# Graph network, ccorr stage: edge features transposed by the host, fp32 message product, combination on VectorE

## The edit

The host also passes the edge features transposed (`edge_t`), and the kernel loads them by columns, one transfer for each tile, in place of edge rows that TensorE turned. The fold of the edges reads them from SBUF. The spectra of nodes and edges have a PSUM tile each. The message product is one plain fp32 product, so that the high and low parts of the sums and of the weights are gone. The product of the spectra is laid out so that one VectorE operation of 1024 elements makes both sums (the sign has moved into `sigma`); GpSimd only gathers. The lags and the orders of the steps are new. For an unsorted edge list a block ahead of the stages gathers and turns the edge features; for a sorted one it is branched over.

```diff
+        with mem, nc.Block() as block:      # block for unsorted lists, every engine in this form
+            @block.tensor
+            def _(pe):
+                with pe.If(pe.value_load(unsorted[0:1, 0:1]) > 0):
...
 # GpSimd
-                def combine(w):
-                    s = w.slot(2)
-                    pool.wait_ge(b_prod, w.t + 1)
-                    need(pool, b_sc, (w.t - 1) * C)
-                    for m, sign in ((0, ALU.add), (1, ALU.subtract)):
-                        nc.gpsimd.tensor_tensor(out=z[:, s, m, :], in0=prod[:, s, 2 * m, :],
-                                                in1=prod[:, s, 2 * m + 1, :], op=sign).then_inc(b_z, 1)
-                    pipelined(pool, ET, [(6, combine), (0, lambda w: gather_nodes(w, 1))])
+                pipelined(pool, ET, [(0, gather_nodes)])
 # SyncE
-                    for j in range(J):
...
-                        sp.dma_start(es[0:n, w.slot(4), j, :], edge_attr[ds(at, n), :]).then_inc(b_es[w.slot(4)], 16)
+                        sp.dma_start(es[:, w.slot(4), :, 0:n], view[:, :, ds(w.t * TILE, n)]
+                                     ).then_inc(b_es[w.slot(4)], 16)
 # TensorE
-                def turn_e(w):
...
+                def dft(w, folded, taken, source, dest, done):
+                    pe.wait_ge(folded, w.t + 1)
+                    for m in range(2):
+                        need(pe, taken, w.t * 2 + m - 1)
+                        nc.tensor.matmul(dest[:, m, :], dft_sb[:, m, :], source[:, w.slot(2), m, :],
+                                         start=True, stop=True).then_inc(done, 1)
 
                 def dft_x(w):
+                    dft(w, b_xf, b_fxc, fold_x, ps_fx, b_fx)
 
                 def dft_e(w):
+                    dft(w, b_ef, b_fec, fold_e, ps_fe, b_fe)
 
                 def message(w):
-                    pe.wait_ge(b_zl, (w.t + 1) * C)
+                    pe.wait_ge(b_sc, (w.t + 1) * C)
                     for j in range(J):
-                        for k, (kw, kz) in enumerate(PRODUCTS):
-                            for c in range(C):
-                                mm = nc.tensor.matmul(ps_m[:, j, :], zp[kz][:, w.slot(2), c, j * P:(j + 1) * P],
-                                                      w_msg[kw][:, c, :], start=(k + c == 0),
-                                                      stop=(k == 2 and c == C - 1))
+                        for c in range(C):
+                            mm = nc.tensor.matmul(ps_m[:, j, :], zs[:, w.slot(2), c, j * P:(j + 1) * P],
+                                                  w_msg[:, c, :], start=(c == 0), stop=(c == C - 1))
-                pipelined(pe, ET, [(0, turn_x), (1, dft_x), (0, turn_e), (5, message), (1, dft_e)])
+                pipelined(pe, ET, [(0, turn_x), (0, dft_e), (1, dft_x), (4, message)])
 # ScalarE
-                def upper_of_e(w):
-                def high_sums(w):
...
-                pipelined(act, ET, [(0, upper_of_x), (1, spectrum_x), (0, upper_of_e), (4, high_sums), (2, load_keep), (5, copy_rows),
-                                    (1, spectrum_e), (6, store_rows)])
+                pipelined(act, ET, [(0, upper_of_x), (0, spectrum_e), (1, spectrum_x), (2, load_keep),
+                                    (4, copy_rows), (5, store_rows)])
 # VectorE
                 def fold_edges(w):
-                    fold(w, ps_e, b_eh, upper_e, fold_e, b_fe, b_ef)
+                    landed(dve, b_es, w)
+                    fold(w, es[:, w.slot(4), 0, :], es[:, w.slot(4), 1, :], fold_e, b_fe, b_ef)
 
                 def multiply(w):
                     s = w.slot(2)
...
-                    v.tensor_tensor(out=prod[:, s, 0, :], in0=fx[:, s, 0, :], in1=fe[:, s, 0, :], op=ALU.mult)
-                    v.tensor_tensor(out=prod[:, s, 1, :], in0=fx[:, s, 1, :], in1=fe[:, s, 1, :], op=ALU.mult)
-                    v.tensor_tensor(out=prod[:, s, 2, :], in0=fx[:, s, 1, :], in1=fe[:, s, 0, :], op=ALU.mult)
-                    v.scalar_tensor_tensor(out=prod[:, s, 3, :], in0=fx[:, s, 0, :], scalar=sig[:, 0:1],
-                                           in1=fe[:, s, 1, :], op0=ALU.mult, op1=ALU.mult).then_inc(b_prod, 1)
+                    v.tensor_tensor(out=prod[:, 0, 1, :], in0=fx[:, s, 1, :], in1=fe[:, s, 0, :], op=ALU.mult)
+                    v.scalar_tensor_tensor(out=prod[:, 1, 1, :], in0=fx[:, s, 0, :], scalar=sig[:, 0:1],
+                                           in1=fe[:, s, 1, :], op0=ALU.mult, op1=ALU.mult)
+                    v.tensor_tensor(out=prod[:, :, 0, :], in0=fx[:, s, :, :], in1=fe[:, s, :, :],
+                                    op=ALU.mult).then_inc(b_prod, 1)
+
+                def combine(w):
+                    dve.wait_ge(b_prod, w.t + 1)
+                    v.tensor_tensor(out=z[:, :, :], in0=prod[:, 0, :, :], in1=prod[:, 1, :, :],
+                                    op=ALU.add).then_inc(b_z, 1)
 
                 def running_sum(w):
                     landed(dve, b_kp, w)
-                    need(dve, b_zl, (w.t - 1) * C)
+                    need(dve, b_msg, w.t - 1)
+                    dve.wait_ge(b_z, w.t + 1)
...
-                def low_sums(w):
-                    for m in range(C):
-                        dve.wait_ge(b_zh, w.t * C + m + 1)
-                        low_part(zp[1][:, w.slot(2), m, :], zs[:, w.slot(2), m, :], zp[0][:, w.slot(2), m, :]
-                                 ).then_inc(b_zl, 1)
-
-                pipelined(dve, ET, [(5, low_sums), (4, running_sum), (0, fold_nodes), (0, fold_edges), (2, multiply)])
+                pipelined(dve, ET, [(2, multiply), (0, fold_edges), (2, combine), (0, fold_nodes), (2, running_sum)])
```

More of the change, by code:

```diff
@@ L75, in pipelined, with gnn_kernel @@
         straight(t)
-def gnn_kernel(nc, x, src, dst, edge_attr, theta_t, theta_b, phi_t, phi_b, w_loop, w_in, loop_rel2,
+def gnn_kernel(nc, x, src, dst, edge_attr, edge_t, theta_t, theta_b, phi_t, phi_b, w_loop, w_in, loop_rel2,
                w_bias, bn_gamma, bn_beta, identity, upper, dft, idft_t, sigma, out):
@@ L105, in gnn_kernel @@
     x1 = nc.dram_tensor("x1", (N, D), F32, kind="Internal").ap()
+    sorted_t = nc.dram_tensor("sorted_t", (D, EP), F32, kind="Internal").ap()
     h_t = nc.dram_tensor("h_t", (NT, P, C * TILE), F32, kind="Internal").ap()
@@ L151, in gnn_kernel @@
         dft_sb = sb("dft_sb", [P, 2, P], at=early)
-        w_msg = [sb(f"w_msg{k}", [P, C, D], F32R, at=early) for k in range(2)]
+        w_msg = sb("w_msg", [P, C, D], at=early)
         src_cols = sb("src_cols", [P, EC], I32, at=early)
@@ L443, in gnn_kernel, with _ @@
         small.close()
+        u_idx = sem("u_idx")
+        u_rows = sem("u_rows")
+        u_turned = sem("u_turned")
+        u_copied = sem("u_copied")
+        u_stored = sem("u_stored")
+        mem = ExitStack()
+        with mem, nc.Block() as block:
+            order_now = sb("order_now", [P, J], I32, at=mem)
+            edge_now = sb("edge_now", [P, J, D], at=mem)
+            edge_cols_t = sb("edge_cols_t", [P, C, TILE], at=mem)
+            ps_u = ps("ps_u", [P, C, TILE], mem)
+            @block.gpsimd
+            def _(pool):
+                with pool.If(pool.value_load(unsorted[0:1, 0:1]) > 0):
+                    b_edge = nc.gpsimd.to_reg(E - 1)
+                    with pool.Fori(0, ET) as t:
+                        nc.gpsimd.tensor_copy(out=order_now[:, :], in_=edge_cols[:, ds(t * J, J)]).then_inc(u_idx, 1)
+                        pool.wait_ge(u_idx, t + 1)
+                        pool.sem_inc(carrier, 1)
+                        for j in range(J):
+                            nc.gpsimd.indirect_dma_start(
+                                out=edge_now[:, j, :], out_offset=None, in_=edge_attr,
+                                in_offset=bass.IndirectOffsetOnAxis(ap=order_now[:, j:j + 1], axis=0),
+                                bounds_check=b_edge, oob_is_err=False).then_inc(u_rows, 16)
+                        pool.wait_ge(u_stored, (t + 1) * 16)
+                        pool.sem_inc(carrier, 1)
+            @block.tensor
+            def _(pe):
+                with pe.If(pe.value_load(unsorted[0:1, 0:1]) > 0):
+                    with pe.Fori(0, ET) as t:
+                        pe.wait_ge(u_rows, (t + 1) * (16 * J))
+                        for c in range(C):
+                            for j in range(J):
+                                last = nc.tensor.transpose(ps_u[:, c, j * P:(j + 1) * P],
+                                                           edge_now[:, j, c * P:(c + 1) * P], ident[:, :])
+                        last.then_inc(u_turned, 1)
+            @block.vector
+            def _(dve):
+                with dve.If(dve.value_load(unsorted[0:1, 0:1]) > 0):
+                    with dve.Fori(0, ET) as t:
+                        dve.wait_ge(u_turned, t + 1)
+                        nc.vector.tensor_copy(out=edge_cols_t[:, :, :], in_=ps_u[:, :, :]).then_inc(u_copied, 1)
+            @block.sync
+            def _(sp):
```

(133 more changed lines are left out.)

## The program it belongs to

```python
def ccorr(a, b):
    return irfft(conj(rfft(a)) * rfft(b), n=256)

# first layer
e = relu((x[dst] - x[src]) @ theta_w.T + theta_b + x[src] @ phi_w.T + phi_b)
m = segment_max(e, dst)
x = layernorm(x + where(isfinite(m), m, 0))
# second layer
loop_msg = ccorr(x, loop_rel) @ w_loop
msg = ccorr(x[src], edge_attr_256) @ w_in
agg = segment_sum(msg, dst) * deg ** -0.5
h = agg + w_bias + loop_msg
h = tanh((h - mean(h)) * rsqrt(var(h) + eps) * bn_gamma + bn_beta)
x = layernorm(x + h)
```

## Where the time went without the edit

| | |
|---|---|
| median of 3 runs | 2439.86 us (2438.04 to 2447.11) |
| span of the profiled execution | 2444.7 us |
| PE / DVE / ACT / POOL busy | 76% / 77% / 63% / 66% of the span |
| ccorr stage in the trace | about 970 to 1499 us |
| DVE busy, 1200 to 1300 us | 100.00 of 100 us |
| PE / ACT / POOL busy, the same stretch | 85.82 / 80.18 / 84.29 us |
| granted TensorE clock, the same stretch | 1.00 of full speed |

### One profiled run, no edit

How to read it: one execution, slowest core, us unless ns; L and a number is a source line. 1 busy time by engine, 2 the same in 40 slices (tenths; PEclk the granted TensorE clock), 3 DMA queues, 4 the chain that set the end, 5 groups by cost and what they waited for, 6 DMA issues and landing times. The chain is left out here.

```text
span 2444.7 us, 40353 instructions
## 1 busy us (share of the span) xinstructions
PE 1862.8 (76%) x9826; PEld 1480.0 (61%) x9826; DVE 1892.2 (77%) x4283; ACT 1550.3 (63%) x2749; POOL 1615.1 (66%) x1625
## 2 busy tenths in 40 slices
PE   3888868788888886788888885888888886555553
PEld 2666757666767664466656655777767765444443
DVE  4999976666676766799999996666666656788887
ACT  2555546666676765687777773444444443899998
POOL 4777737777777775888888864777777775233333
PEclk9999989999988998899999997999999999555555
DMA  2555556766666665555555534666565554999998
GB/s 82 189 186 184 184 196 183 216 198 209 203 197 188 204 189 176 159 174 171 167 170 170 171 106 151 220 209 193 190 197 181 185 185 146 355 401 400 401 401 315
DMA packets 210840, 513.47 MB, mean 210 GB/s; under 512 B 44776, under 2 KB 94126, under 8 KB 210796
## 3 DMA queue, kind: packets, MB, share of 16 engines
q1 hardware_dynamic: 92072, 225.96, 29.3%
q10 hardware_dynamic: 62276, 199.50, 20.9%
q0 software_dynamic: 56448, 87.51, 12.6%
HBM read 387.04 MB, written 192.50 MB: 237 GB/s over the span
## 5 line engine op out<-in xcount | busy, mean ns | idle before, releaser
L462 POOL DMA_INDIRECT mg<-max_rows,idx x392 | 423.6, 1081 | 148.8 <-issue 103.8
L462 POOL DMA_INDIRECT ag<-agg_rows,idx x392 | 395.8, 1010 | 149.4 <-issue 104.9
L816 PE MATMUL p_ps_a<-w_dst,p_xt_sb 128*128 128x256 f32 x1568 | 402.1, 415 | 93.6 <-ACT p_xt_sb L835 93.6
L816 PEld LDWEIGHTS p_ps_a<-w_dst,p_xt_sb 128*128 128x128 f32 x1568 | 320.5, 210 | 151.9 <-ACT p_xt_sb L835 95.6
L1251 PE MATMUL q_ps_h<-q_xt,w_h 128*128 128x512 f32 x1176 | 330.4, 417 | 89.5 <-DVE an L1332 89.4
L462 POOL DMA_INDIRECT b_xs_sb<-x,idx x196 | 270.8, 1382 | 71.0 <-issue 50.3
L489 PE MATMUL ps_y<-ident,th 128*128 128x128 f32 (+1 forms) x784 | 189.5, 422 | 167.8 <-ACT th L1414 139.4
L1251 PEld LDWEIGHTS q_ps_h<-q_xt,w_h 128*128 128x128 f32 x1176 | 211.8, 194 | 141.5 <-issue 102.6
L489 PEld LDWEIGHTS ps_y<-ident,th 128*128 128x128 f32 (+1 forms) x784 | 151.5, 220 | 205.5 <-DVE r_res L1461 154.1
L462 POOL DMA_INDIRECT xs<-in_x,idx x196 | 223.2, 1139 | 74.0 <-issue 48.9
L1332 DVE TENSOR_SCALAR an<-ag,norm_node 128x256 f32<-128x256 f32 x392 | 122.7, 374 | 189.1 <-DMA ag<-agg_rows,idx 189.1
(11 more groups left out here) (151 smaller groups left out, 4271.6 us busy)
## 6 DMA issues: line engine op xcount, KB each, us to landing
x_ring<-x SPq DMA_DIRECT2D x194, 512.0 KB, 6.0
p_x<-in_x SPq DMA_DIRECT2D x97, 512.0 KB, 4.3
x<-yo ACTq DMA_DIRECT2D x97, 512.0 KB
out<-r_yo ACTq DMA_DIRECT2D x97, 512.0 KB, 6.5
h_t<-hs ACTq DMA_DIRECT2D x73, 512.0 KB, 2.9
ht<-h_t SPq DMA_DIRECT2D x73, 512.0 KB, 7.3
max_rows<-rows ACTq DMA_DIRECT2D x49, 512.0 KB, 4.0
agg_rows<-b_rows_sb ACTq DMA_DIRECT2D x49, 512.0 KB, 2.7
```

The lines of the kernel that those rows point to most:

```text
L462: nc.gpsimd.indirect_dma_start(out=dest[:, w.slot(4), j, :], out_offset=None, in_=table, in_offset=bass.IndirectOffsetOnAxis(ap=idx[:, rin ...
L816: mm = nc.tensor.matmul(ps_a[0:n, w.slot(2), j, :], xt[:, w.slot(2), c, j * P:j * P + n], w_dst[:, c, :], start=(c == 0), stop=(c == C - 1))
```

## Timing with the edit

The kernel now needs 9.8% more time.

The changed kernel takes 2681.47 us (median of 4 runs, 2680.74 to 2681.8) against 2440.68 us before (4 runs), a ratio of 1.098 with an interval of 1.0959 to 1.1: 241 us slower. The prediction was 2423 us, and its range of 2398 to 2442 us does not hold the result.

What follows compares the result with a forecast made beforehand. The prediction took a once-per-tile loop through three engines to bound the ccorr stage, 10.0 to about 9.85 us. Steady tiles 5, end 9, start 5, weight split 1, less 2 for a block, made 18 us: 2423 us, range 2398 to 2442.

Steps and rivals of the forecast that it cites:

- lie beside the wait, not in the loop: Ccorr stage: combine, fold_nodes and the scans (1.27 us each) were said not to add to the time per tile.
- its loop: Ccorr stage, once per tile: multiply, fold_edges, dft_e to its first half, spectrum_e, spectrum_x, next multiply; 9.85 us with handovers.
- VectorE's stretched product: First product in ccorr, 2292 ns against 678 ns for its equal while GpSimd adds; the stretch should go.
- the wide sum: VectorE's new 1024-wide combination in ccorr, estimated at 1.2 us from twice 678 ns less one start.
- VectorE's need: VectorE's work per ccorr tile after the change, summed with starts overlapped: about 8.3 us.
- The skipped block: The extra block of the unsorted branch, skipped for a sorted list, costs about 2 us.
- The end: Last multiply to last row copy, 20 us before: multiply, combine, scans 6 us, message 3.5, copy 1.2; 9 us less.
- The start: Start of ccorr: edges need no transpose and fold early, 5 us; one weight split goes, 1 us.
- Twelve operations of VectorE: VectorE in ccorr before the change: about 9.2 of 10.0 us a tile, the rest being the stretched first product.
- The way to the other side: Ccorr loop takes 10.4 us, by jitter or fp32 message delaying dft_e; 43 x 0.4 us eat the ends; about 2442 us.
- ends of 13 us: Gains outside ccorr's steady tiles: 9 us at the end, 5 and 1 at the start, less 2 for the block.

## Review

### Why the prediction was wrong

**Main cause.** The change moved the scan from a lag of four tiles to two, and its two waits came to end late in each round. The message product went only from lag five to four; since it reads the sums directly now, it has to free one of only two buffers of sums, so the scan of tile t-2 waited for the message of tile t-4, which TensorE does behind both dfts of the same round. And the keep row stayed at lag two, where it had been two rounds ahead of the scan: it is now wanted in the round in which ScalarE issues it, behind the node dft too. Either wait pulls the dft of the edges, the rest of the round and the scan into one chain: VectorE stood 92.5 of 200 us ahead of the scan, and the pitch rose from 9.98 to 15.22 us per tile, (15.22 - 9.98) x 48 = 252 us; the start and the end of the stage, 8 us shorter each, take that to the 236 us by which the stage grew, and the medians lie 241 us apart. Taking one wait away gave almost nothing (2669.7 us with the keep row early, 2676.7 us with four buffers of sums, one run each, against 2681.5 us), since the other ends within half a microsecond of it. Taking both away gave 2444.2 us, 237 us less with the same arithmetic. With two buffers kept, the message at lag three and the keep row early the time was 2440.7 us (one run). Even so the change gained nothing: 2444.2 us are 0.25% more than the kernel before took beside it (2438.6 us).

**The step that failed.** The prediction said that combine, fold_nodes and the scans "lie beside the wait, not in the loop", and so put them at nothing in the pitch. The semaphores that free a buffer or announce a transfer had no place in its loop. The scan's code has three waits (keep row, sums' buffer, combination), and two of them closed a longer loop. The loop that ruled, from the timeline of the changed kernel: multiply and fold_edges 3.7 us, handover 0.1, both dfts 6.2 (a round later 5.0), message 3.6, handover 0.1, scans 2.4, together 16.1 (14.9). It was there to be summed beforehand, all but the low clock: with both dfts at the 3.5 us that they take at the full clock in the kernel without the scan's waits, the same sum gives an estimated 13.4 us.

**What the low clock adds.** TensorE waits 5.3 us a round for the fold, and the granted clock of the stretch falls from 0.98 to 0.83. Within a round it is at one of the two levels: 0.50 of full speed, which is 1.2 GHz, while the edge dft ran from 1305.1 to 1309.0 us, and 1.00, which is 2.4 GHz, under the message from 1311.4 to 1315.0. The transform of the edges, right behind the wait, takes 1061 ns an instruction where the same form took 593 before. The Trainium skill, TensorE: Matmul & The Clock Gate, "What's actually happening", says that "the default state is throttled, and activity releases the throttle"; the trace agrees, with 1061 ns behind waits of 5.3 us a round, and 615 ns in the kernel without the scan's waits that takes the nodes' dft and spectra ahead of the edges', where that wait came to 4.0 us in the whole stage. The low clock follows from the two waits: it came back to 0.95 to 0.97 when they were gone, with the fp32 product unchanged. But it is part of the price: 15.22 less the 13.4 us of the sum above is an estimated 1.8 of the 5.2 us that the pitch lost.

**Buffers or distance.** The Trainium skill, Perfetto Trace Analysis, "Optimization Strategy", says that the same gap repeating can mean that there isn't room for the next tile (buffer count, tile sizes). Here that was half of it: doubling the buffers of the sums alone moved the pitch by 0.07 us, and with the other wait gone a smaller lag did the same as more buffers.

**What held.** VectorE's stretched product was gone (2292 to 666 ns) with GpSimd's additions, the wide sum took 1217 ns where 1.2 us were estimated, and VectorE's need was 8.4 us a tile (82.0 of 100 us busy at a pitch of 10.21) where 8.3 were summed. The Trainium skill, SBUF — State Buffer, "Who interferes with whom", says that a VectorE instruction with two inputs in SBUF contends with a GpSimd instruction that reads SBUF; those two numbers agree, and in the trace before a first product of 2.90 us from 1298.40 lies under GpSimd's two additions, 1298.24 to 1300.74. No run puts the additions back alone. It was also right that VectorE would not set the pace, and that a loop through multiply, edge fold, edge dft, both spectra and the next multiply is there: once the scan's waits were gone it set the pitch. Turning the order of nodes and edges on TensorE and ScalarE around opened it, and the time fell from 2444.2 to 2406.0 us. The skipped block was put at about 2 us, and the stage starts 1.8 us later (971.7 instead of 969.9).

**Sizes that were off even there.** They are read from the traced run of the kernel with four buffers and the early keep row. The loop was put at 9.85 us and measured 10.21: TensorE waits 1.8 us a round in it, and some edge transforms start at the low clock, where the first copy comes 1.8 us after the dft's start instead of 1.2. So the pitch rose by 0.23 us, 11 us in 48 steps, where it was to fall by 5 us in all. The end was put at 11 us from the last multiply to the last row copy and measured 15.6, because three messages are still left and follow each other at 4.95 us each (3.72 of product and 1.24 for the copy that frees the one PSUM tile), not in the shadow of the scans: 5 us gained and not 9. The start went the other way: from the start of the stage to the first product it took 17.5 us against 29.0 before, 11.5 us less where 6 were put. Together the stage came out 5 us shorter (526.6 against 531.5) and not 20. The traced run was the fastest of ten (2440.2 us); the 4 us from there to their median of 2444.2 can't be placed.

**Slips that did not decide.** Twelve operations of VectorE were put at 9.2 us a tile, with the stretch of the first product as the rest of 10.0; but that stretch is 2.29 - 0.68 = 1.6 us, which leaves 8.4. No term of the forecast uses the 9.2.

**The way to the other side** that was named (a loop of 10.4 us by jitter or by the message in TensorE's way, 2442 us) put the message in the wrong place: as a load on TensorE it cost nothing that shows, for with it in every round the edge dft still waits 1.8 us for the fold and not for TensorE; as the thing that the scan waited for it closed the loop that cost the 241 us, together with the keep row. Its own terms give 2444 us and not 2442, since 43 x 0.4 = 17 us lost stand against ends of 13 us.

### What to carry to other kernels

When a change moves a step to another lag, write down for each of its waits, those for free buffers and for small transfers too, in which round and behind which steps of its own engine the releaser runs; a buffer ring of n only helps if the reader lags the writer by less than n rounds. When two waits in front of one instruction end together, remove both before judging either: here one alone was worth 12 us, the other 5, in single runs, and both together 237. And look for what lets both go: here it was the end of the same dft. And try the order of an engine's steps so that what has been ready since the last round goes ahead of what is made in this one: that was worth 38 us (2444.2 to 2406.0 us).

### What the runs showed of the hardware that was not expected

The clock feeds back on a chain of handovers. The granted clock was 0.98 from 1200 to 1400 us in the kernel before, and 0.83 in the changed one, where TensorE waits 5.3 us a round for the fold. The instructions that ran slow were the ones right behind that wait, which are on the chain here: 1061 ns for the edge transforms, while the message that follows later in the round took 379 ns an instruction, as it did in the kernels without the scan's waits. In the kernel with both waits removed a round whose edge transform met the low clock (0.56 of full speed from 1301.5 to 1305.0 us) took 11.05 us, from 1301.56 to 1312.61, and the next one, at 1.00, took 9.94 us, to 1322.55. Single waits count too: in the kernel with the nodes' dft ahead of the edges' TensorE was busy 90 of the 100 us from 1300 to 1400, with waits of up to 7 us for gathered rows, and its granted clock was 0.91.
